# A transformer block with planned steps: order of the first loads and of the set-up, and a new table of planned times

**Profiler page.** The page is one execution under the profiler, slowest core; times in us unless marked ns, Lnnn a source line. Parts: engine busy times, 40 slices in busy tenths (PEclk is TensorE's granted clock), DMA queues, the critical chain, the costliest instruction groups (busy, mean ns, idle before and its releaser), DMA issues.

```text
span 2957.3 us, 62370 instructions
## 1 busy us (share of the span) xinstructions
PE 2502.1 (85%) x19213; PEld 1489.6 (50%) x19213; DVE 2136.6 (72%) x6037; ACT 2214.6 (75%) x5506; POOL 1114.7 (38%) x2125
## 2 busy tenths in 40 slices
PE   2688888888888888888888888888888888888886
PEld 2355555555555555555555555545555555555543
DVE  2677778777778877778877777877777887777753
ACT  0478877778777778787777877777877777788763
POOL 1143434343334343343434343434333433434231
PEclk7799999999999999999999999999999999999996
DMA  3111000111100111100011100011110011110000
GB/s 107 38 37 39 26 29 27 39 37 39 32 27 28 34 37 39 39 26 28 28 39 37 39 29 28 24 39 37 39 36 27 24 33 37 39 37 24 15 3 4
DMA packets 97414, 98.27 MB, mean 33 GB/s; under 512 B 7428, under 2 KB 83652, under 8 KB 96964
## 3 DMA queue, kind: packets, MB, share of 16 engines
q1 hardware_dynamic: 97092, 94.29, 9.9%
HBM read 59.62 MB, written 29.36 MB: 30 GB/s over the span
## 4 chain that ended last, share of the span: by engine, by line
PE 40%; ACT 23%; DVE 19%; issue 13%; POOL 3%; DMA 1%; SPq 1%; ACTq 0%; DVEq 0%; POOLq 0%
PE banks L1424 7%; ACT PT L855 6%; DVE negm L1082 6%; PE banks L1369 4%; PE banks L1458 4%; PE banks L1474 3%; PE banks L1514 3%; PE banks L1432 3%; PE banks L1356 3%; PE banks L1336 2%; ACT qT L903 2%; DVE Sm L1205 2%; ACT qs L886 2%; PE banks L1486 2%; ACT gel L933 2%
## 5 line engine op out<-in xcount | busy, mean ns | idle before, releaser
L760 POOL TENSOR_SCALAR Pr<-Pr,rsum 128x128 f32<-128x128 f32 (+1 forms) x1024 | 396.2, 403 | 918.2 <-DVE rsum L1211 918.2
L1082 DVE TENSOR_REDUCE negm<-banks 128x4 f32<-128x1024 f32 x512 | 614.8, 1214 | 152.4 <-PE banks L1336 152.4
L855 ACT ACTIVATE PT<-banks 128x1024 f32<-128x1024 f32 x512 | 516.4, 1036 | 89.5 <-PE banks L1356 89.0
L792 POOL TENSOR_TENSOR rot<-qs,rope 128x256 f32<-128x256 f32 x512 | 357.6, 728 | 199.6 <-ACT qs L886 196.1
L1424 PE MATMUL banks<-fqkv,sh 128*128 128x512 f32 x768 | 389.4, 616 | 30.1 <-ACT PT L855 20.5
L911 ACT ACTIVATE Pr<-Sm,nmx 128x128 f32<-128x128 f32 x512 | 203.9, 398 | 186.6 <-DVE nmx L1205 140.2
L1458 PE MATMUL banks<-con,Pr 128*128 128x128 f32 x1536 | 278.6, 291 | 58.7 <-POOL Pr L760 57.6
L1369 PE MATMUL banks<-PT,vaug 128*32 128x256 f32 x4096 | 274.1, 384 | 48.2 <-ACT PT L855 26.0
L1336 PE MATMUL banks<-KA,QA 56*128 56x256 bf16 x2048 | 204.6, 279 | 85.3 <-DVE negm L1082 26.3
L779 POOL COPY sh<-yT 64x256 f32<-64x256 f32 x128 | 50.1, 391 | 600.7 <-DVE yT L1233 323.6
L885 ACT ACTIVATE qsq<-banks 128x512 f32<-128x512 f32 x256 | 156.8, 612 | 137.2 <-PE banks L1424 137.2
(11 more groups left out here) (178 smaller groups left out, 5312.7 us busy)
## 6 DMA issues: line engine op xcount, KB each, us to landing
scratch<-parts SPq DMA_DIRECT2D x64, 384.0 KB, 2.7
QA<-scratch SPq DMA_DIRECT2D x128, 96.0 KB
KA<-scratch SPq DMA_DIRECT2D x128, 96.0 KB
QA<-scratch SPq DMA_DIRECT2D x128, 64.0 KB
KA<-scratch SPq DMA_DIRECT2D x128, 64.0 KB
xt<-x_dram SPq DMA_DIRECT2D x32, 128.0 KB, 2.1
QA<-scratch SPq DMA_DIRECT2D x128, 32.0 KB
KA<-scratch SPq DMA_DIRECT2D x128, 32.0 KB
```

Source lines behind the costliest of these rows:

```text
L760: ins = pool.tensor_scalar(v, v, rsum[:, s, t:t + 1], 1.0, ALU.mult, ALU.mult)
L792: ins = pool.tensor_tensor(r[:, :, hf * z:hf * z + hf], q[:, :, hf * (1 - z):hf * (1 - z) + hf], sn[:, :, hf * z:hf * z + hf].broadcast_to ...
L855: act.activation(PT[:, slot("P", b, p)], pair("ST", b, p), ACT.Exp).then_inc(end("st_exp", b, p), 1)
L1082: dve.tensor_reduce(negm[:, :, :, p], pair("S", b, p), AX.X, ALU.max, negate=True).then_inc(end("s_max", b, p), 1)
```

**Timings so far.**

| What | Value |
|---|---|
| Median of 3 runs | 2960.54 us (2957.61 to 2960.78) |
| The profiled execution's own time | 2959.06 us |
| Its span in the trace | 2957.3 us |
| TensorE busy | 2502.1 us, 85% of the span |
| ScalarE busy | 2214.6 us, 75% |
| VectorE busy | 2136.6 us, 72% |
| GpSimd busy | 1114.7 us, 38% |
| Mean granted TensorE clock | 0.978 |
| DMA traffic | 98.27 MB, mean 33 GB/s |
| Chain that ended last | TensorE 40%, ScalarE 23%, VectorE 19%, "issue" 13%, GpSimd 3%, DMA 1% of the span |

**Task.**

```python
mod = (silu(c) @ wmod).reshape(32, 6, 1, 128)      # c: 32x128, wmod: 128x768
sa, ca, ga, sb, cb, gb = (mod[:, i] for i in range(6))
ga, gb = (sign(g) * max(abs(g), 0.25) for g in (ga, gb))
h = layernorm(x) * (1 + ca) + sa
x = x + ga * attn(h)
h = layernorm(x) * (1 + cb) + sb
x = x + gb * ffn(h)

def attn(h):
    long = mha(h, 16 heads of 8)                   # softmax(q k^T / sqrt(8)) v, then w_out
    seg  = argmax(h @ protos.T)                    # one of 8 segments per token
    short = mha(h, 16 heads of 8, mask seg == seg) # a token alone in its segment keeps h
    return concat(long, short) @ fus_w.T + fus_b

def ffn(x):
    for l in range(2):
        q, k, v = split(shift_token(x) @ wqkv[l])  # 8 heads of 64
        q, k = rotary_xpos(l2norm(q) * qs[l], l2norm(k) * ks[l])
        x = x + local_attention(q, k, v, window 64) @ wo[l]
        a, g = split(layernorm(shift_token(x)) * lg[l] + lb[l]) @ w1[l] + b1[l])
        x = x + (a * gelu(g)) @ w2[l] + b2[l]
    return x
```

**Modification.** It divides the 16 loads into five groups with a semaphore each (modulation, constants, first weights, rotary, layers); loads `c`, `w_mod` and x of batch 0 first; and hangs the parts of the set-up in front of the first step that uses them, by a new argument `ahead` of `run`. The rotary and layer loads are issued after the first group of loads, the layers' ones in front of the first `mload`. The folding of the layers' biases (24 matmuls on TensorE, 14 operations on VectorE) goes to the first `fus` of batch 0, and `QA` and `KA` are cleared behind the folding of the attention's weights. `gather` of half m waits for `scatter` of that half alone. Some durations in `ops` and the whole of `WHEN` and `PERIOD_US` are replaced, and with them the order of the steps of every engine in all batches.

```diff
-        op("f_h", *v, on="dve", us=1.17 if n else 1.54, ...)
+        op("f_h", *v, on="dve", us=1.20 if n else 1.68, ...)
...
-                op("rot_sin", *vj, on="pool", us=1.7, ...)
+                op("rot_sin", *vj, on="pool", us=1.45, ...)
...
-        op("clamp", *v, on="dve", us=0.5, ...)
+        op("clamp", *v, on="dve", us=0.22, ...)
...
-PERIOD_US = 87.3199
+PERIOD_US = 87.2363
...
-    "stats": {(): 102.071},
-    "xrstd": {(): 111.571},
-    "norm": {(): 132.826},
+    "stats": {(): 89.774},
+    "xrstd": {(): 101.547},
+    "norm": {(): 125.578},
...
-    "mload": {(0,): 244.031, (1,): 267.21},
+    "mload": {(0,): 211.34, (1,): 237.62},
...
-    "out": {(): 453.418},
-    "out_copy": {(): 465.839},
-    "store": {(): 504.955},
+    "out": {(): 444.883},
+    "out_copy": {(): 461.513},
+    "store": {(): 521.71},
...
-        N_LOADS = 16
-        N_SET = 18
+        N_MOD, N_CON, N_FIRST, N_ROPE, N_LAYERS = 2, 2, 6, 2, 4
+        N_SET = 10
 
-        def run(engine, steps):
+        def run(engine, steps, ahead=()):
+            ahead = dict(ahead)
             for _, n in PLAN:
+                if n[0] in ahead:
+                    ahead.pop(n[0])()
                 if n[0] in steps:
                     steps[n[0]](*n[1:])
...
-            for dst, src in ((wqk[:], w_qk), (wv[:], w_v), (pro[:], protos), (wo[:], w_o), (wf[:], w_f), (col[:], cols),
-                             (con[:, 0:c], consts[:, 0:c]), (rotary, consts[:, c:e]), (con[:, c:c + NT * NSEG], consts[:, e:CONST_W]),
-                             (qsc, qk_scale), (fqkv[:], w_qkv), (fwo[:], w_out), (fw1[:], w_1),
-                             (fw2[:], w_2), (ct, c_t), (wmod, w_mod)):
-                sp.dma_start(dst, src).then_inc(w_loaded, 16)
-
-            sp.wait_ge(set_dve, 5)
-            for m in range(2):
-                r = 64 * m + ROW_MAX
-                sp.dma_start(KA[r:r + 2, :, :], onesb[:, :].unsqueeze(1).broadcast_to([2, PAIRS, S])).then_inc(ones_loaded, 16)
+            for dst, src in ((ct, c_t), (wmod, w_mod)):
+                sp.dma_start(dst, src).then_inc(mod_loaded, 16)
+
+            def first_loads():
+                for dst, src in ((con[:, 0:c], consts[:, 0:c]), (con[:, c:c + NT * NSEG], consts[:, e:CONST_W])):
+                    sp.dma_start(dst, src).then_inc(con_loaded, 16)
+                for dst, src in ((col[:], cols), (wo[:], w_o), (wf[:], w_f), (wqk[:], w_qk), (pro[:], protos), (wv[:], w_v)):
+                    sp.dma_start(dst, src).then_inc(first_loaded, 16)
+
+            def later_loads():
+                for dst, src in ((rotary, consts[:, c:e]), (qsc, qk_scale)):
+                    sp.dma_start(dst, src).then_inc(rope_loaded, 16)
+                sp.wait_ge(set_dve, N_SET)
+                for m in range(2):
+                    r = 64 * m + ROW_MAX
+                    sp.dma_start(KA[r:r + 2, :, :], onesb[:, :].unsqueeze(1).broadcast_to([2, PAIRS, S])).then_inc(ones_loaded, 16)
+
+            def layer_loads():
+                for dst, src in ((fqkv[:], w_qkv), (fwo[:], w_out), (fw1[:], w_1), (fw2[:], w_2)):
+                    sp.dma_start(dst, src).then_inc(layers_loaded, 16)
 
             def x_load(b):
                 ...
                 sp.dma_start(xt[:, b % 2], x[b].rearrange("(t p) d -> p t d", p=P)).then_inc(end("x_load", b), 16)
+                if b == 0:
+                    first_loads()
...
             def gather(b, k):
-                for m in range(2):
-                    sp.wait_ge(*done("scatter", b, m))
                 if b >= 1:
                     sp.wait_ge(*done("st", b - 1, PAIRS // 2 * k + PAIRS // 2 - 1))
                 slots = slice(PAIRS // 2 * k, PAIRS // 2 * k + PAIRS // 2)
                 for m in range(2):
+                    sp.wait_ge(*done("scatter", b, m))
...
-            run(sp, {"x_load": x_load, "scatter": scatter, ...})
+            run(sp, {"x_load": x_load, "scatter": scatter, ...},
+                {"scatter": later_loads, "mload": layer_loads})
...
-            run(pool, {"xrstd": xrstd, ...})
+            run(pool, {"xrstd": xrstd, ...},
+                {"rot_sin": lambda: pool.wait_ge(rope_set, 8)})
...
-            act.wait_ge(w_loaded, 16 * N_LOADS)
+            act.wait_ge(mod_loaded, 16 * N_MOD)
             act.activation(sil[:, 0, :], ct, ACT.Exp, scale=-1.0).then_inc(sil_exp, 1)
-            act.wait_ge(set_dve, 9)
             act.wait_ge(sil_step, 15)
-            act.wait_ge(fold_step, 20)
-            act.wait_ge(set_pool, 9)
-            act.wait_ge(set_dve, N_SET)
...
+            ahead = {"xb": lambda: act.wait_ge(fold_step, 6), "qk_copy": lambda: act.wait_ge(set_dve, N_SET),
+                     "oht_copy": lambda: act.wait_ge(set_pool, 9), "turn_copy": lambda: act.wait_ge(rope_set, 8), "ga_gelu": lambda: act.wait_ge(late_step, 14)}
...
+            def set_mods():       # the operations on the modulation, the fold of the attention's weights, then:
+                ...
+                dve.tensor_copy(identb[:], ident).then_inc(set_dve, 1)
+                ...
+                dve.memset(QA[:], 0.0).then_inc(set_dve, 1)
+                dve.memset(KA[:], 0.0).then_inc(set_dve, 1)
+                dve.wait_ge(set_pool, 9)
+
+            def set_rope():       # the 8 operations on rope, behind rope_loaded
+                ...
+            def fold_layers():
+                dve.wait_ge(*done("fus", 0))
+                dve.wait_ge(late_full, 1)
+                ...               # 12 additions to the layers' biases, 2 scalings of fw1
...
+                {"hot": set_mods, "v_copy": set_rope, "fus_x1": fold_layers, "rot_cos": lambda: dve.wait_ge(rope_set, 8),
+                 "ga_gate": lambda: dve.wait_ge(late_step, 14)})
...
-            pe.wait_ge(w_loaded, 16 * N_LOADS)
+            pe.wait_ge(mod_loaded, 16 * N_MOD)
             pe.wait_ge(sil_step, 3)
             for k in range(6):
-                ins = pe.matmul(banks[0][:, 0, B * k:B * k + B], wmod[:, k, :], sil[:, 3, :], start=True, stop=True)
+                ins = pe.matmul(banks[2][:, 2, B * k:B * k + B], wmod[:, k, :], sil[:, 3, :], start=True, stop=True)
             ins.then_inc(mod_full, 1)
...
+            pe.wait_ge(con_loaded, 16 * N_CON)
+
+            def fold_weights():   # transpose of wo, products with wf, behind first_loaded
+                ...
+            def hidden_bias():
+                pe.wait_ge(layers_loaded, 16 * N_LAYERS)
+                for sm, n in freed("FUS", 0):
+                    pe.wait_ge(sm, n)
+                ...               # the matmuls of fw1 with lb, before in the set-up
+                ins.then_inc(late_full, 1)
...
+                {"qk": fold_weights, "oht": set_done, "st": lambda: pe.wait_ge(ones_loaded, 32), "fus": hidden_bias, "gg": lambda: pe.wait_ge(late_step, 14)})
```

More of the change, by code:

```diff
@@ L175, in ops @@
         for k in range(2):
-            op("mparts", b, k, on="dve", us=0.79, after=[("s_max", b, p) for p in range(PAIRS // 2 * k, PAIRS // 2 * k + PAIRS // 2)]
+            op("mparts", b, k, on="dve", us=0.88, after=[("s_max", b, p) for p in range(PAIRS // 2 * k, PAIRS // 2 * k + PAIRS // 2)]
                + [("mturn", b - 1, k)])
@@ new lines @@
+    "stats": {(): 89.774},
+    "xrstd": {(): 101.547},
+    "norm": {(): 125.578},
+    "xnt": {(): 145.194},
+    "h": {(): 144.339},
+    "xb": {(): 146.204},
+    "logit": {(): 166.066},
+    "hot": {(): 167.699},
+    "oht": {(): 174.993},
+    "oht_copy": {(): 177.259},
+    "oht_rows": {(): 175.886},
+    "qk": {(0,): 162.405, (1,): 158.28},
+    "qk_copy": {(0,): 168.434, (1,): 161.99},
+    "qk_split": {(0,): 183.819, (1,): 179.019},
+    "scatter": {(0,): 185.769, (1,): 184.162},
+    "sing": {(): 223.914},
@@ new lines @@
+    "sing_mask": {(): 234.011},
+    "v": {(): 222.195},
+    "v_copy": {(): 226.851},
+    "gather": {(0,): 192.533, (1,): 201.958},
+    "seg_rows": {(0,): 189.854, (1,): 205.691},
+    "s": {(0,): 198.785, (1,): 203.742, (2,): 210.888, (3,): 212.116, (4,): 213.544, (5,): 214.512, (6,): 215.864,
+        (7,): 216.319, (8,): 230.931, (9,): 234.153, (10,): 239.282, (11,): 239.662, (12,): 240.168, (13,): 241.581,
+        (14,): 242.747, (15,): 254.848},
+    "s_max": {(0,): 192.739, (1,): 211.018, (2,): 214.523, (3,): 216.126, (4,): 218.45, (5,): 218.807, (6,): 219.493,
+        (7,): 219.782, (8,): 234.614, (9,): 237.03, (10,): 238.822, (11,): 241.129, (12,): 247.13, (13,): 250.072,
+        (14,): 253.255, (15,): 253.761},
@@ new lines @@
+    "pv": {(0,): 255.514, (1,): 257.67, (2,): 261.143, (3,): 263.621, (4,): 267.686, (5,): 271.925, (6,): 277.952,
+        (7,): 284.4},
+    "pv_copy": {(0,): 261.989, (1,): 268.342, (2,): 273.29, (3,): 280.132},
+    "oq": {(0,): 290.927, (1,): 288.939},
+    "oq_norm": {(0,): 282.896, (1,): 282.401},
+    "ont": {(): 291.406},
+    "ont_copy": {(): 289.374},
+    "proj": {(): 292.721},
+    "proj_bias": {(): 292.253},
+    "fus": {(): 296.73},
+    "fus_x1": {(): 298.832},
```

(137 more changed lines are left out.)

206 lines of the change are left out of this document (40 added, 166 removed), and 18 rows, old and new, of the table WHEN.

**Predicted.** The start was taken as bound by waiting for all loads, the middle by order and hand-overs, with no engine full. 2960.5 - 16.5 (start) - 2 (order) = 2942 us, 8 times in 10 within 2924 to 2956.

**Effect.** Faster: a run takes 1.0% less time than it did.

| | before | after |
|---|---|---|
| Median of 3 runs | 2960.54 us (2957.61 to 2960.78) | 2927.22 us (2927.17 to 2931.64) |
| The profiled execution's own time | 2959.06 us | 2927.22 us |
| Its span | 2957.3 us | 2925.4 us |
| TensorE busy | 2502.1 us | 2497.0 us |
| Mean granted TensorE clock | 0.978 | 0.977 |

The ratio is 0.9895, with a 95% interval of 0.9873 to 0.9918: 33.3 us less by the medians, 31.9 us by the two spans. It is faster.

The account below looks back on a forecast made before the run.

Parts of the forecast that it names:

- The first copy of q and k near 19 us, 20 earlier: Start, batch 0: with w_mod second in the queue, this copy moves from 39.53 us to near 19, 20 earlier.
- Net 15 to 18 us from the start: Start of the kernel: what remains of the earlier first copy after part is given back; 16.5 us in the sum.
- said to run beside the transfers that gather q and k: Start: the layers' loads run beside the gathers; no size was given.
- The folding of the layers' biases, priced at 6 us: Batch 0's first fusion: bias matmuls and their additions return there, about 6 us, with TensorE already about 80% busy.
- The 3 us from a gather that waits for its own half: The fill: a gather waiting for its own half only gains perhaps 3 us, once.
- 0.05 us less over 31 periods, 2 us: Every batch in the middle: central guess for the new order's effect on the period, its direction not given by the rows.
- The strongest way to the other side: Every batch: a hand-over met late costs 0.7 us a period, 22 us, about 2966 us; slower by over 0.2%: 0.08.

**Why the time fell, and where the prediction's sum was right by luck.**

The prediction was 2942 us, 2924 to 2956, faster; the kernel took 2927.22. Direction and range held, the range by 3.2 us, but the sum had 16.5 us from the start and 2 from the order, and the runs show the opposite weights. By parts of the trace the 31.9 us are 3.7 up to batch 1's fusion, 15.8 over the 30 distances of two batches behind it and 12.4 in the last batch's run-out. That the total came out near is luck: too much from the start stood in for too little from the order and for nothing from the end.

**The main cause is the new order of the steps.** With the old set-up and only the new table of times the kernel took 2939.99 us against 2961.87, ratio 0.9929 (0.9914 to 0.9944). With only the new set-up it took 2950.93 us, 0.9963 (0.9950 to 0.9976). The gains, 21.9 and 10.9 us, come to 32.8 of the whole change's 33.3. They are medians; in the single traces the two spans are only 15.5 and 7.5 us shorter, so that the halves simply add up is not shown.

**"The first copy of q and k near 19 us, 20 earlier" was right.** The prediction had it move up because nothing waits for all 16 loads any more, with the clearing of two tiles now just ahead of it. It stands at 18.08 us instead of 39.53. Three rows gave it: what the engine waited for (the last of 16 loads), a landing time of a similar load, and the durations of the two clearings.

**"Net 15 to 18 us from the start" was too much.** The set-up alone brought 10.9 us. Of the 21.9 us that the first scores gained (65.69 to 43.80) batch 1's fusion kept 3.7 in the changed kernel. Two losses are shown. The loads of the layers' weights were said to run beside the transfers that gather q and k, and no price was put on it; they stretched the first reload of the scores' maxima from 2.7 to 10.1 us. With them issued earlier the wait is 2.7 us again and batch 1's fusion 6.8 us sooner. The folding of the layers' biases, priced at 6 us, came back as foreseen: without it that fusion is 4.7 us sooner still. A third part belongs to the order, which with the old set-up makes this fusion 7.5 us later; why was not looked into. The 3 us from a gather that waits for its own half did not appear: the first gather still started behind both stores, at 29.40 us, as half 0 is stored last.

**"0.05 us less over 31 periods, 2 us" is the step that failed.** The distance of two batches fell from 87.57 to 87.05 us, 15.8 us over 30. Nearly all of it hangs on the order of seven steps of ScalarE in each batch, six copies and a gelu: with these put back into the old order in the changed kernel the distance is 87.53 us and the kernel takes 2952.14 us, against 2959.05 for the kernel before beside it; put alone into the kernel before they give 87.36 us and 2952.69. In the changed kernel the price of the old order is visible: the copy that TensorE's scores wait for stands behind a copy of v that nobody needs yet, the scores begin 0.46 us later after the gelu, and over 20 batches TensorE waits 20.7 us for such copies instead of 12.5, 0.41 of the 0.48 us a batch. In the kernel before the same steps act elsewhere: TensorE's wait ahead of these scores stays (26.7 and 26.8 us), and what falls is its wait for the gelu, from 14.9 us to 1.1 and 9.4 for a copy in its place. Alone they bring 0.21 us a batch, so the other 0.31 need the rest of the new order as well; which steps of it was not tried. The median of 2952.14 us is some 10 us more than the distance explains, and that stays open. So does what the banks of PSUM add, which are dealt out differently with the order.

**The last batch was missing from the sum.** From its fusion to the end it was 123.3 us before and 110.9 after. The other engines' busy times are the same to 1 us; TensorE's fell from 85.20 to 73.34 us at a granted clock of 0.90 instead of 0.76. Over the traces of all eight kernels (before, changed and six variants) this part goes with the clock: 110.9 us at 0.90, 114.2 to 116.2 at 0.82 to 0.86, 119.9 to 123.3 at 0.76 to 0.78. All traces with the new table are in the first two groups, and all with the old one in the last, but one trace of each kernel does not show that the order sets the clock there.

**The strongest way to the other side**, a hand-over met late in every batch for 0.7 us, named the right kind of cause: hand-overs did move in every batch, by 0.52 us, but to the good side. The sum gave them 2 us because no row said their direction.

**What to carry to other kernels.**

Cut a software pipeline's span into fill, distance times batches, and tail before summing; a head start in the fill is worth only what arrives at its end (21.9 us at the first scores here became 3.7 at batch 1's fusion), while half a microsecond per batch is worth 16 over 30 batches. Where an engine's order is fixed, look for work that nobody waits for yet standing just ahead of the one result that the next engine needs, and read the waits again for each kernel: the same few steps moved different hand-overs in two kernels that differ in the rest of their order. Large loads that are needed late are better issued in an idle stretch of the DMA engines than in front of a small transfer that is waited for; here that was worth 6.8 us at batch 1's fusion, and little of it was seen at the end.

**What the runs showed of the hardware.**

The first reload of the maxima, two transfers of 8 KB, took 10.1 us behind 3.1 MB of loads from the same issuing engine, and 2.7 us without them. TensorE's clock is at both of its levels in the last 120 us of kernels whose mean granted clock is 0.98: the same eight products took 3.76 us at a granted 0.50 and 1.98 us at 1.00, and the same 383 matmuls cost 73.3 to 85.2 us of busy time. A load of ScalarE's tables took 1.28 us, and the activation behind it began at once (919.98 to 921.27).
